# Order of ScalarE's leaky step and exponential in the attention of the second layer

### What is the reference?

```python
h = (x @ W.T).reshape(n, H, D)                      # n = 2048, H = 8, D = 16
a_src = jnp.einsum('nhd,hd->nh', h, attn_src)
a_dst = jnp.einsum('nhd,hd->nh', h, attn_dst)
attn = a_src[:, None, :] + a_dst[None, :, :]
attn = attn + adj_matrix[:, :, None] * edge_W[:, 0] + edge_b
attn = jnp.where((adj_matrix > 0)[:, :, None], attn, -jnp.inf)
attn = jnp.where(attn >= 0, attn, 0.2 * attn)       # leaky
attn = jax.nn.softmax(attn, axis=1)
h_out = jnp.einsum('ijh,jhd->ihd', attn, h)
```

### What does the change do?

In ScalarE's loop the exponential of unit g is issued ahead of the leaky step of unit g+2 instead of behind it. All waits, counts and operands are as they were. The semaphores that a leaky step waits for are unchanged: X of its unit, and the exponential three units before it.

```diff
                 leaky(0)
                 leaky(1)
                 for g in range(NU):
+                    exps(g)
                     if g + 2 < NU:
                         leaky(g + 2)
-                    exps(g)
```

### Where does the old version spend its time?

The page is one execution under the profiler, slowest core; times in us unless marked ns, Lnnn a source line. Parts: engine busy times, 40 slices in busy tenths (PEclk is TensorE's granted clock), DMA queues, the critical chain, the costliest instruction groups (busy, mean ns, idle before and its releaser), DMA issues. The chain is left out here.

```text
span 1877.1 us, 19818 instructions
## 1 busy us (share of the span) xinstructions
PE 1483.1 (79%) x6620; PEld 617.2 (33%) x6700; DVE 1432.4 (76%) x1659; ACT 1227.5 (65%) x1424; POOL 214.8 (11%) x112
## 2 busy tenths in 40 slices
PE   6998878776677786577777787766977669999996
PEld 4674323332232223222222222223532143433333
DVE  5335379999749999799898989877756757788874
ACT  6665666664469996599999999962118824444432
POOL 0000058877200000000000000011001100000000
PEclk9999989999889998799999999996989979999998
DMA  8105422222222220444444444423446325555541
GB/s 313 72 1 203 180 67 73 66 66 73 78 82 85 90 90 23 146 142 169 164 158 155 159 168 160 144 82 113 171 157 212 113 101 169 165 171 168 169 134 45
DMA packets 84668, 239.24 MB, mean 127 GB/s; under 512 B 10627, under 2 KB 16910, under 8 KB 80718
## 3 DMA queue, kind: packets, MB, share of 16 engines
q1 hardware_dynamic: 84566, 237.96, 38.1%
HBM read 201.03 MB, written 36.90 MB: 127 GB/s over the span
## 5 line engine op out<-in xcount | busy, mean ns | idle before, releaser
L1485 PE MATMUL l_acc<-l_E,l_V 128*32 128x512 f32 x1024 | 136.4, 604 | 98.5 <-ACT l_E L1528 71.1
L1519 ACT ACTIVATE l_ps<-l_X,l_ad,l_per_head 128x1024 f32<-128x1024 f32 x160 | 193.6, 1211 | 20.0 <-DVE l_X L1555 4.7
L2390 ACT ACTIVATE l_U<-l_ps,l_e 128x1024 f32<-128x1024 f32 x96 | 106.9, 1114 | 136.8 <-PE l_ps L2290 136.8
L2301 PE MATMUL l_acc<-l_W,l_hW 128*128 128x512 f32 x384 | 186.0, 607 | 12.5 <-DVE l_W L2441 6.1
L1308 ACT ACTIVATE l_t<-l_masked,l_ad 128x1024 bf16<-128x1024 f32 x180 | 181.1, 1259 | 0.0
L979 DVE TENSOR_TENSOR_SCAN l_hs<-l_dA,l_state,l_dBu 128x512 f32<-128x512 f32 x128 | 157.1, 1271 | 16.4 <-POOL l_dBu L719 7.5
L1530 ACT ACTIVATE l_E<-l_ps 128x1024 f32<-128x1024 f32 x160 | 161.3, 1008 | 8.7 <-PE l_ps L1474 8.7
L2441 DVE TENSOR_TENSOR l_W<-l_U,adjT 128x1024 f32<-128x1024 f32 x96 | 117.5, 1224 | 60.9 <-ACT l_U L2390 60.4
L1562 DVE SCALAR_TENSOR_TENSOR l_ps<-adjT,l_per_head,l_X 128x1024 f32<-128x1024 f32 x96 | 124.1, 1292 | 46.9 <-ACT l_E L1528 41.5
L719 POOL TENSOR_TENSOR l_dBu<-adjT,l_bc 128x1024 f32<-128x1024 f32 x64 | 150.5, 2359 | 54.5 <-DVE l_hs L979 39.6
L1474 PE MATMUL l_ps<-l_BT,ident_b 128*128 128x512 bf16 x496 | 150.2, 382 | 0.8
(11 more groups left out here) (370 smaller groups left out, 2652.1 us busy)
## 6 DMA issues: line engine op xcount, KB each, us to landing
l_BT<-adj_masks SPq DMA_DIRECT2D x128, 512.0 KB, 3.3
l_mk<-l_masks SPq DMA_DIRECT2D x96, 512.0 KB, 3.6
adjT<-in_adjT SPq DMA_DIRECT2D x16, 1024.0 KB, 6.7
l_bc<-l_b_rows SPq DMA_DIRECT2D x64, 256.0 KB, 3.1
l_masks<-l_mk SPq DMA_DIRECT2D x32, 512.0 KB, 3.7
adj_bf<-l_adj_b SPq DMA_DIRECT2D x32, 256.0 KB, 2.0
adj_masks<-l_mask SPq DMA_DIRECT2D x16, 512.0 KB, 2.9
l_BT<-l_masks SPq DMA_DIRECT2D x16, 512.0 KB, 3.9
```

The costliest lines, as they stand in the source:

```text
L1485: mm = pe.matmul(acc[ds(c * 32, 32), :], V[:, ds((jb * H2 + h) * VW, 32)], E[:, (2 * G + c // 2) % ER, ds(c % 2 * CH, CH)], start=jb == 0, ...
L1519: act.activation(ps[:, g % PR, :, :].rearrange("p q c -> p (q c)"), X[:, g % XR, :], ACT.Prelu, bias=ad[:, jb, h:h + 1], scale=of_heads["e ...
L2301: mm = pe.matmul(acc[:, q, :], hW[:, jb, :], W[:, g % 2, ds(q * CH, CH)], start=jb == 0, stop=jb == NB - 1, skip_group_check=True)
```

### How long did it take before?

| | |
|---|---|
| median of 3 runs | 1879.42 us (1877.12 to 1885.12) |
| profiled execution | 1878.91 us |
| its span | 1877.1 us |
| busy of the span: TensorE, VectorE, ScalarE, GpSimd | 1483.1 (79%), 1432.4 (76%), 1227.5 (65%), 214.8 us (11%) |
| attention of the second layer | 769.3 to 1246.5 us of the span |

### What happened to the run time?

The kernel now needs 0.68% less time.

Eight runs of each kernel, taken together: 1869.61 us median after the change (1864.08 to 1873.65) against 1880.18 before (1877.12 to 1885.40). The ratio is 0.9932, with a 95% interval of 0.9920 to 0.9944: 0.7% faster, 12.8 us by the ratio (the two medians lie 10.6 us apart). The profiled execution took 1867.01 us, span 1865.2.

A forecast was written before the change was run, and what follows sets the result against it. ScalarE was taken as the bound of the second layer's attention. 4.3 us from 31 turns and 7.4 at the heads, with 0.5 lost at the start, came to 11.7 us less: 1867 us, range 1861 to 1870 (8 in 10: 1850 to 1878).

The forecast's parts named there:

- The gap is a wait for the direct predecessor: On ScalarE, a leaky step waits for the exponential directly ahead; reordering cuts 1.10 and 1.29 us to 0.93 and 1.11.
- the two pairs that bounded it: Two instruction pairs elsewhere in the trace, taken to give 0.90 and 0.95 us from exponential to leaky step; 0.93 was used.
- The rival that called the gap the instruction's own: Exponential to leaky step on ScalarE stays at 1.10 and 1.29 us without any wait: 1893 us, slower; chance 0.12.
- the leaky step's own chain: ScalarE's leaky step, TensorE's shift, then that unit's exponential: at least 2.34 us, binding by 0.28, 0.10 and 0.28 a turn.
- Rival (b): ScalarE's handover to TensorE's shift after a leaky step costs 0.14 us, not 0.05: 1875 us; chance 0.22 with nearby smaller gains.
- Rival (c): TensorE's shift stays hidden, so ScalarE's floor of 13.67 us a turn holds: 1846 us; chance 0.10 including what lies between.
- some 20 us: ScalarE idle time before plain exponentials, put down to TensorE's last shift matmuls: two gaps near 0.28, one near 0.10 a turn.
- The heads: Where a new head begins, ScalarE's extra 1.05 us wait, paid by seven heads, is swallowed by the new turn: 7.4 us.
- It did cover: VectorE needs 12.85 us a turn, under 14.38, so its leaky steps and X steps were to absorb the later ScalarE steps.
- its wait for E7: VectorE's leaky step of unit 10 waits for unit 7's exponential on ScalarE; this wait was to remain after the change.
- the same table: The prediction's list of start times for one turn of eight units in the new order, ending at 14.38 us against 14.52.
- the second chain: Odd unit's exponential, TensorE's weighing, next odd unit's shift, its exponential: 3.14 or 3.32 us between odd exponentials.

The follow-up runs named there:

- E8: Not a run: ScalarE's exponential of unit 8, the first unit of the next turn of eight.
- E9: Not a run: ScalarE's exponential of unit 9, the second unit of the next turn of eight.
- E3: Not a run: ScalarE's exponential of unit 3, units numbered modulo 8; a turn is timed from one to the next.
- E4: Not a run: ScalarE's exponential of unit 4, units numbered modulo 8.
- E5: Not a run: ScalarE's exponential of unit 5, units numbered modulo 8.
- E6: Not a run: ScalarE's exponential of unit 6, units numbered modulo 8.
- E7: Not a run: ScalarE's exponential of unit 7, units numbered modulo 8.
- L8: Not a run: ScalarE's leaky step of unit 8, the first unit of the next turn of eight.
- E1: Not a run: ScalarE's exponential of unit 1, here the second at the start of the stage.
- E0: Not a run: ScalarE's exponential of unit 0, here the first at the start of the stage.

### Why the prediction came out right

*The gap is a wait for the direct predecessor.* Right: 0.92 and 1.09 against the 0.93 and 1.11 taken; adding the wait again brings 1.12 and 1.28 back. Of the two pairs that bounded it, the one with an instruction in between (0.90) was the nearer. The rival that called the gap the instruction's own falls. The Trainium skill ("Perfetto Trace Analysis", Optimization Strategy) says only that too few buffers can be behind a recurring gap, and here they were not: ps still has three slots, and the gap is gone.

*Most of it is given back by the leaky step's own chain.* Right in place and size: E8 to E9 and E3 to E4 at 1.20 (forecast 1.19), E5 to E6 at 1.20 (1.19), E5 to E7 3.32 (3.32). Rival (b), a dearer handover, is refuted by the same rows: it wanted 1.28. Rival (c), the floor, was not reached by the change, and is reached once the shift is shorter. One sign was read in the wrong unit: "some 20 us" of idle time was foretold, and it is 14.2. The sum of 0.28, 0.10 and 0.28 is time by starts, while the profile counts idle time from the end of the record ahead, which is 0.10 later than the next start could be. By starts the three waits are 0.29, 0.11 and 0.29, 21 us in 31 turns.

*The heads.* Right: the turn with a head is 14.32. The forecast had only 0.06 us to spare there (7.73 in 7.79), and the 0.04 over the usual turn are what sticks out. Moving the copy in the old order measured this part by itself, 7.8 us of stage against 7.4.

*VectorE.* It did cover, but one sign read differently than foretold: its wait for E7 was to stay, and of the idle time before its leaky steps next to nothing is left. First before, then after the change:

```profile
L1562 DVE SCALAR_TENSOR_TENSOR l_ps<-adjT,l_per_head,l_X 128x1024 f32<-128x1024 f32 x96 | 124.1, 1292 | 46.9 <-ACT l_E L1528 41.5 <-ACT l_E L1530 4.9
L1562 DVE SCALAR_TENSOR_TENSOR l_ps<-adjT,l_per_head,l_X 128x1024 f32<-128x1024 f32 x96 | 123.9, 1290 | 2.6 <-ACT l_E L1530 0.8 <-DVE l_X L1555 0.3
```

The leaky step of unit 10 still starts 0.10 after E7 ends (1000.13 to 1000.23); what stands ahead of it now is an X that waits for L8, and the idle time is there (waited in all, times, longest):

```profile
DVE l_X L1555 <- ACT l_ps L1519: 23.9, 48, 1.1
```

*The sum.* The stage was forecast at 458.5 and measured 455.11. The 3.4 us are the turn, 14.38 forecast and 14.28 measured, 31 x 0.10: L to E is 1.13 and not 1.15, and E to L 0.92 and not 0.93. At the start E1 came 1.44 after E0 instead of 1.73. By spans this was undone by what varies outside the stage (2.7 us less ahead of it, 5.9 more behind it), so that 1867 and the median of 1869.61 agree this well is in part luck: the stage gained 15.1 us where 11.7 were summed, the whole 10.6 by medians, 11.9 by spans and 12.8 by the ratio. The median lies just inside the upper end of the forecast's own range, 1861 to 1870.

What the prediction did not see is that the same table, read the other way, shows a better order. It named the places where one exponential stands between a leaky step and its own, and the second chain; pairs of leaky steps avoid the first and need the weighing moved for the second.

### What carries over to other kernels?

In this kernel an activation that must wait for the activation directly ahead of it cost 0.2 us more than one that need not, and the profile showed it as idle time without a releaser; one other instruction between them removed it. Before reordering, lay each chain across the engines against the time that the queue offers between its ends, since the place that an instruction gives up may be what hid another engine's answer. And look for where each engine's work stands relative to the wait, in all queues at once: against the changed kernel the pairs alone were some 24 us slower and the late weighing alone no more than 5 us faster, while both together, with each weighing at its own place and the copy moved, were some 21 us faster, 34 us in all against the kernel before.

### What did the runs show of the hardware?

Taking a quarter of the matmul records out of the stage made the old kernel slower: TensorE, busy for 62% of the stage instead of 78%, was granted 0.90 of its upper clock instead of 1.00, with single weighings at 1.93 us instead of 1.07, on a path whose other parts did not change. With filler matmuls of zeros behind the signal the clock was 0.99 again, and 8.2 us of the stage came back. In the new order, with as little work per unit, busy 65%, it held 0.98. In the old order without them no turn at full clock took more than 14.51 us, and in the two other runs the turns that stood out by more than 0.3 us were those with time at half clock.
